# 320 slots an expert, with a half tile that two experts share, and the padding issued by POOL between pairs of heads

## What was changed

An expert has 320 slots: two whole tiles of 128 rows and a half tile of 64. Even experts put the half tile in partitions 0 to 63 and odd ones in 64 to 127, and the weighted halves of two experts go out in one send after the odd one, so a pair of experts takes five sends instead of six. The unused half of the third tile stays zero. The fills move from SyncE's queue to POOL: 20 at the start, then two after each pair of heads.

```diff
-PT = 112
-CAP = CAPT * PT
+HALF_P = P // 2
+CAP = 2 * P + HALF_P
+FILL_P, FILL_T = 80, 4
-FILLS = (6, 14, 6, 14, 6, 12, 6)
+FIRST_FILLS, STEP_FILLS = 20, 2
...
+        def half(k):
+            return slice((k % 2) * HALF_P, (k % 2 + 1) * HALF_P)
+        def used(k):
+            return slice((k % 2) * HALF_P, (k % 2) * HALF_P + CAP)
+        def tile_cols(k, j):
+            at = (j + k % 2) % CAPT * P
+            return slice(at, at + P)
...
-                sp.dma_start(xt[k][0:PT, :, :].rearrange("p t d -> p (t d)"),
-                             routed[bass.ds(row, CAP), :].rearrange("(p t) d -> p (t d)", p=PT)).then_inc(xt_in[k], 16)
+                sp.dma_start(xt[k][:, 0:2, :].rearrange("p t d -> p (t d)"),
+                             routed[bass.ds(row, 2 * P), :].rearrange("(p t) d -> p (t d)", p=P)).then_inc(xt_in[k], 16)
+                sp.dma_start(xt[k][half(k), 2, :], routed[bass.ds(row + 2 * P, HALF_P), :]).then_inc(xt_in[k], 16)
...
+            pool.wait_ge(s_padrow, 1)
+            def fill(first, end):
+                with pool.Fori(first, end) as e:
+                    pool.dma_start(routed[bass.ds(e * REG, CAP), :].rearrange("(p t) d -> p (t d)", p=FILL_P),
+                                 pad_rows[0:FILL_P, :, :].rearrange("p t d -> p (t d)")).then_inc(prefill_done, 16)
+            fill(0, FIRST_FILLS)
...
+            for i, e in enumerate(range(FIRST_FILLS, NE, STEP_FILLS)):
+                pool.wait_ge(s0_done, i + 1)
+                fill(e, e + STEP_FILLS)
             pool.wait_ge(prefill_done, 16 * NE)
...
                 pool.wait_ge(oa_out, q * 4 + k + 1)
-                pool.wait_ge(ob_out, q * 4 + k + 1)
                 carry_wait(pool)
-                for j in range(CAPT):
+                for j in range(2):
...
+                if k % 2 == 1:
+                    pool.wait_ge(ob_out, q * 4 + k + 1)
+                    carry_wait(pool)
+                    pool.indirect_dma_start(
+                        out=pairs, out_offset=bass.IndirectOffsetOnAxis(ap=tok_two[k // 2][:, 0:1], axis=0),
+                        in_=osb_two[k // 2][:, :], in_offset=None, bounds_check=T * TOPK - 1,
+                        oob_is_err=False).then_inc(sent_two[k // 2], 16)
...
-                        last = pe.transpose(ps_tx[c][:, j * PT:(j + 1) * PT], xt[k][0:PT, j, c * P:(c + 1) * P],
-                                            ident[0:PT, 0:PT])
+                        last = pe.transpose(ps_tx[c][:, tile_cols(k, j)], xt[k][:, j, c * P:(c + 1) * P], ident)
...
                     if n >= 4:
                         dve.wait_ge(sent[k], earlier_sends(q))
+                        if k % 2 == 0:
+                            dve.wait_ge(sent_two[k // 2], q * 16)
...
+                    dve.tensor_copy(tok[k][:, :], places[:, :, bass.ds(e + IXC, 1)].rearrange("p j o -> p (j o)"))
+                    dve.tensor_copy(tok_two[k // 2][half(k), :], rest_places[:, bass.ds(e + IXC, 1)])
...
+                    dve.tensor_scalar(osb_two[kk // 2][half(kk), :], ps_ob[kk % 2][half(kk), 0:D],
+                                      wgt[kk][half(kk), 2:3], None, ALU.mult).then_inc(ob_out, 1)
```

More of the change, by code:

```diff
@@ L83, in program @@
         bos = sb("bos", [P, D])
-        pad_rows = sb("pad_rows", [P, CAPT, RW])
+        pad_rows = sb("pad_rows", [P, FILL_T, RW])
         xall = sb("xall", [P, NT, D])
@@ L127, in program @@
         xT = sb("xT", [P, DC, P])
-        tok = [sb(f"tok{i}", [P, CAPT], i32) for i in range(4)]
+        tok = [sb(f"tok{i}", [P, 2], i32) for i in range(4)]
+        tok_two = [sb(f"tok_two{i}", [P, 1], i32) for i in range(2)]
         wgt = [sb(f"wgt{i}", [P, CAPT]) for i in range(4)]
@@ L146, in program @@
                                      for n in ("wq", "wk", "wv")]
-            gt = qkp[1][:, :, :].bitcast(fp32).rearrange("p v c -> p (v c)")[:, 0:NE * OVT].rearrange("p (e o) -> p e o", o=OVT)
             xnT = [esb(f"xnT_{v}", [P, DC, SEQ], fp32r) for v in ("hi", "lo")]
@@ L154, in program @@
             pt = [[esb(f"pt{h}_{i}", [P, 3 * P]) for i in range(PAIRS)] for h in range(2)]
+            gt = esb("gt", [P, NE, OVT])
         whi = [sb(f"whi{i}", [P, WW], fp32r) for i in range(4)]
@@ L160, in program @@
         xhi, xlo = ([sb(f"x{n}{i}", [P, DC, CAP], fp32r) for i in range(2)] for n in ("hi", "lo"))
-        hhi, hlo = ([sb(f"h{n}{i}", [P, CAP], fp32r) for i in range(2)] for n in ("hi", "lo"))
+        hhi, hlo = ([sb(f"h{n}{i}", [P, CAPT * P], fp32r) for i in range(2)] for n in ("hi", "lo"))
         sg = [sb(f"sg{i}", [P, CAP]) for i in range(2)]
         hT = [sb(f"hT{i}", [P, CAP]) for i in range(2)]
-        osb = [sb(f"osb{i}", [P, CAPT, D]) for i in range(4)]
+        osb = [sb(f"osb{i}", [P, 2, D]) for i in range(4)]
+        osb_two = [sb(f"osb_two{i}", [P, D]) for i in range(2)]
         psum_k = [sb(f"pair_sum{i}", [P, D]) for i in range(2)]
@@ L205, in program @@
         oa_ps, ob_ps, oa_out, ob_out = sem("oa_ps"), sem("ob_ps"), sem("oa_out"), sem("ob_out")
-        sent, tw_ready = [sem(f"sent{i}") for i in range(4)], sem("tw_ready")
+        sent, sent_two = [sem(f"sent{i}") for i in range(4)], [sem(f"sent_two{i}") for i in range(2)]
+        tw_ready, spare_zero = sem("tw_ready"), sem("spare_zero")
         v_pad, v_ld, v_tx, v_xT, v_gu, v_sg, v_h = (sem("v_" + n) for n in ("pad", "ld", "tx", "xT", "gu", "sg", "h"))
@@ L254, in earlier_sends @@
         def earlier_sends(q):
-            return q * (16 * CAPT)
+            return q * (16 * 2)
+        def half(k):
[5 more added lines that the diff above has]
+            return slice(at, at + P)
         def unit(b, s):
@@ L275, in _ @@
             sp.dma_start(xall[:, QT:NT, :], x[SEQ:T, :].rearrange("(t p) d -> p t d", p=P)).then_inc(s_xrest, 16)
[L276 to L282, removed]
             def held(s, value):
@@ L307, in stacks @@
                                      parts[i, v, heads].rearrange("h d t -> d h t")).then_inc(stacks_in[half], 16)
-            firsts, peeled = [sum(FILLS[:i]) for i in range(len(FILLS))], len(FILLS) // 2
-            fill(0, FILLS[0])
             parts_out(0)
@@ L313, in _ @@
             stacks(0, 1)
[L314 to L320, removed]
+            with sp.Fori(0, NB - 1) as b:
                 parts_out(b + 1)
@@ L377, in _ @@
                 sp.wait_ge(sent[k], earlier_sends(NE // 4))
+            for done in sent_two:
+                sp.wait_ge(done, 16 * (NE // 4))
             def pairs_in(t):
@@ L427, in send @@
                 pool.wait_ge(oa_out, q * 4 + k + 1)
-                pool.wait_ge(ob_out, q * 4 + k + 1)
                 carry_wait(pool)
-                for j in range(CAPT):
+                for j in range(2):
                     pool.indirect_dma_start(
-                        out=pairs, out_offset=bass.IndirectOffsetOnAxis(ap=tok[k][0:PT, j:j + 1], axis=0),
-                        in_=osb[k][0:PT, j, :], in_offset=None, bounds_check=T * TOPK - 1,
+                        out=pairs, out_offset=bass.IndirectOffsetOnAxis(ap=tok[k][:, j:j + 1], axis=0),
+                        in_=osb[k][:, j, :], in_offset=None, bounds_check=T * TOPK - 1,
                         oob_is_err=False).then_inc(sent[k], 16)
+                if k % 2 == 1:
[5 more added lines that the diff above has]
+                        oob_is_err=False).then_inc(sent_two[k // 2], 16)
             order = list(reversed(range(TOPK)))
@@ L664, in turn @@
             def turn(q, k):
-                pe.wait_ge(xt_in[k], (q + 1) * 16)
+                pe.wait_ge(xt_in[k], (q + 1) * 32)
                 for c in range(DC):
@@ L670, in turn @@
                     for j in range(CAPT):
-                        last = pe.transpose(ps_tx[c][:, j * PT:(j + 1) * PT], xt[k][0:PT, j, c * P:(c + 1) * P],
-                                            ident[0:PT, 0:PT])
+                        last = pe.transpose(ps_tx[c][:, tile_cols(k, j)], xt[k][:, j, c * P:(c + 1) * P], ident)
                     last.then_inc(tx_ps[c], 1)
+            pe.wait_ge(spare_zero, 1)
             turn(0, 0)
@@ L698, in expert @@
                     for j in range(CAPT):
-                        dst = ps_oa[kk % 2][0:PT, j * D:(j + 1) * D] if j < 2 else ps_ob[kk % 2][0:PT, 0:D]
+                        dst = ps_oa[kk % 2][:, j * D:(j + 1) * D] if j < 2 else ps_ob[kk % 2][:, 0:D]
                         o = split_product(dst, lambda c: (slice(None), slice(DC * 2 * INTER, WW)),
-                                          lambda c: (slice(None), slice(j * PT, (j + 1) * PT)),
+                                          lambda c: (slice(None), tile_cols(kk, j)),
                                           (whi[kk], wlo[kk]), (hhi[kk % 2], hlo[kk % 2]), 1, swap=True)
@@ L832, in x_out @@
                     wait(act, u_ps, q * 4 + (k - 1))
-                    act.copy(xhi[k % 2][:, c, :], ps_tx[c][:, 0:CAP]).then_inc(xh_ready[c], 1)
```

(32 more changed lines are left out.)

## The program it belongs to

```python
x = L0_attn_x                                     # (8, 256, 256)
x = x + attn(layernorm(x), wq, bq, wk, bk, wv, bv, wo, bo)   # causal, 16 heads
h = layernorm(x).reshape(-1, 256)
probs = softmax(h @ gate_w.T)                     # 64 experts
topk_w, topk_idx = top_k(probs, 8)
combine = (one_hot(topk_idx, 64) * topk_w[..., None]).sum(axis=1)
for e in range(64):
    g, u = h @ w13[e][:128].T, h @ w13[e][128:].T
    out += combine[:, e, None] * ((silu(g) * u) @ w2[e].T)
x = x + out.reshape(x.shape)
```

## The kernel as it stood

| stretch (us) | what runs | PE busy | DVE busy | ACT busy | POOL busy | DMA share |
|---|---|---|---|---|---|---|
| 0 to 50 | attention, with fills | 22.69 | 23.07 | 17.28 | 20.70 | 0.98 |
| 50 to 100 | attention, with fills | 37.37 | 28.60 | 32.33 | 0.00 | 0.99 |
| 100 to 150 | attention, with fills | 33.69 | 27.77 | 26.04 | 0.00 | 1.04 |
| 200 to 250 | attention, with scatters | 42.90 | 38.98 | 40.59 | 27.50 | 0.78 |
| 450 to 500 | expert loop | 45.82 | 38.87 | 37.42 | 39.02 | 0.88 |
| 625 to 671 | sum of the pairs | 0.00 | 34.11 | 0.00 | 0.00 | 0.84 |

### One profiled run, no edit

The page is one execution under the profiler, slowest core; times in us unless marked ns, Lnnn a source line. Parts: engine busy times, 40 slices in busy tenths (PEclk is TensorE's granted clock), DMA queues, the critical chain, the costliest instruction groups (busy, mean ns, idle before and its releaser), DMA issues.

```text
span 670.6 us, 13357 instructions
## 1 busy us (share of the span) xinstructions
PE 463.7 (69%) x3577; PEld 423.2 (63%) x3577; DVE 456.6 (68%) x1262; ACT 383.2 (57%) x1159; POOL 353.0 (53%) x338
## 2 busy tenths in 40 slices
PE   2377956768879798762299897899899789861000
PEld 1276846657768686641299897798889788850000
DVE  5345654848887878667378777687778777751877
ACT  2265754748778687641278776677678677730000
POOL 6320000007766446377777787877777777773000
PEclk9867877979898998885599999989899999995555
DMA  8999999999787879263699897888888788834996
GB/s 278 233 325 264 308 337 245 390 247 240 216 218 207 169 215 165 97 240 130 223 313 294 273 289 247 259 273 275 266 277 294 251 268 282 273 116 184 387 351 235
DMA packets 74560, 170.23 MB, mean 254 GB/s; under 512 B 12841, under 2 KB 38876, under 8 KB 72480
## 3 DMA queue, kind: packets, MB, share of 16 engines
q1 hardware_dynamic: 57072, 129.97, 65.7%
q0 software_dynamic: 17456, 39.89, 17.8%
HBM read 89.00 MB, written 86.17 MB: 261 GB/s over the span
## 4 chain that ended last, share of the span: by engine, by line
DMA 30%; issue 10%; DVE 9%; PE 7%; POOL 5%; ACT 2%; POOLq 1%; SPq 0%; DVEq 0%; ACTq 0%
DMA pairs<-osb,tok 23%; POOL pairs L431 4%; DMA rows<-pairs 3%; DMA xall<-pairs 2%; PE bank L661 2%; ACT pr L779 2%; POOL routed L422 1%; PE bank L511 1%; DVE osb L1157 1%; DVE xlo L1122 1%; DVE nm L989 1%; PE bank L671 1%; DMA routed<-rows,slots 1%; DVE wlo L1127 1%; PE bank L555 1%
## 5 line engine op out<-in xcount | busy, mean ns | idle before, releaser
L431 POOL DMA_INDIRECT pairs<-osb,tok x192 | 205.8, 1072 | 58.5 <-issue 55.8
L422 POOL DMA_INDIRECT routed<-rows,slots x128 | 125.5, 981 | 182.7 <-DMA routed<-pad_rows 113.4
L779 ACT ACTIVATE pr<-bank,nm 128x256 f32<-128x256 f32 (+1 forms) x256 | 103.9, 417 | 84.6 <-DVE nm L989 83.0
L989 DVE TENSOR_REDUCE nm<-bank 128x2 f32<-128x512 f32 x64 | 44.1, 690 | 70.5 <-PE bank L530 69.7
L661 PE MATMUL bank<-xhi,whi 128*128 128x336 f32 x256 | 88.2, 344 | 0.0
L661 PE MATMUL bank<-xhi,wlo 128*128 128x336 f32 x256 | 82.6, 323 | 0.0
L661 PE MATMUL bank<-xlo,whi 128*128 128x336 f32 x256 | 82.5, 322 | 0.0
L671 PE MATMUL bank<-cst,xt 112*128 112x112 f32 x384 | 51.3, 272 | 45.0 <-DVE xlo L1122 25.0
L671 PEld LDWEIGHTS bank<-cst,xt 112*128 112x128 f32 x384 | 41.2, 147 | 51.8 <-DVE xlo L1122 26.6
L856 ACT CAST hhi<-hT 128x336 fp32r<-128x336 f32 x64 | 30.3, 473 | 62.6 <-DVE hT L1141 60.0
L1122 DVE TENSOR_TENSOR xlo<-bank,xhi 128x336 fp32r<-128x336 f32 x128 | 58.6, 498 | 10.4 <-ACT xhi L833 10.3
(11 more groups left out here) (168 smaller groups left out, 1239.8 us busy)
## 6 DMA issues: line engine op xcount, KB each, us to landing
routed<-pad_rows SPq DMA_DIRECT2D x64, 462.0 KB, 11.4
xt<-routed SPq DMA_DIRECT2D x64, 462.0 KB, 4.6
wexp<-experts_dram SPq DMA_DIRECT2D x65, 384.0 KB, 3.6
xall<-pairs SPq DMA_DIRECT2D x8, 1024.0 KB, 7.0
rows<-pairs SPq DMA_DIRECT2D x8, 1024.0 KB, 7.2
q_stack<-parts SPq DMA_DIRECT2D x48, 128.0 KB
k_stack<-parts SPq DMA_DIRECT2D x48, 128.0 KB
parts<-q_parts SPq DMA_DIRECT2D x8, 512.0 KB, 4.7
```

Of the source, the lines that this page charges most:

```text
L422: pool.indirect_dma_start(out=routed, out_offset=bass.IndirectOffsetOnAxis(ap=slots[:, t, k:k + 1], axis=0), in_=rows[:, t, :], in_offset= ...
L431: pool.indirect_dma_start(out=pairs, out_offset=bass.IndirectOffsetOnAxis(ap=tok[k][0:PT, j:j + 1], axis=0), in_=osb[k][0:PT, j, :], in_of ...
L779: last = act.activation(dst[s % 2][:, h, :], src[:, h * n:(h + 1) * n], ACT.Exp, bias=nm[:, s % 2, maxima + h:maxima + h + 1], scale=1.0, ...
L989: dve.reduce_max(nm[:, s % 2, 0:2], ps_s1[s % 2][:, :].rearrange("p (h k) -> p h k", h=2), axis=AX.X, negate=True).then_inc(nm1_ready, 1)
```

## Measured

Run time went up by 4.1%.

The kernel takes 695.48 us after the change (693.04 to 699.85, 4 runs) against 666.39 us before: ratio 1.0414, 95% interval 1.0358 to 1.047. The profiled execution's span is 698.2 us, 27.6 us longer than that of before.

What follows compares the result with a forecast made beforehand. The prediction took POOL's sends to bound the expert loop, TensorE close behind, and full DMA the attention stage. From 665 us: minus 12 loop, minus 3 backlog, minus 6 attention, plus 15 overflow, giving 659 us, range 640 to 684.

Steps and rivals of the forecast that it cites:

- loads of the stacks no longer queue behind 14 fills: minus 6: Attention stage, DMA full for 150 us: smaller fills and stack loads no longer queued behind fills save 6 us.
- a twentieth fewer bytes: Attention stage: the fills shrink by a twentieth of their 29.6 MB, counted within the minus 6 us.
- The overflow term, "plus 15": After the expert loop: sixteen slots fewer push likeliest one more expert over, adding one overflow tile in series, 15 us.
- minus the 3 of backlog: End of the expert loop: the overflow tile no longer waits for POOL's backlog, saving 3 us.
- The loop's number: Expert loop: goes from 266 to about 254 us, minus 12 us.
- POOL's sends cease to be the limit: Expert loop: 160 sends remain, 219 us of POOL or 3.4 us an expert, so POOL no longer limits.
- the shared tile's send sets 4.0: Expert loop: the shared half tile's chain of places, send and landing takes about 8 us for two experts, 4.0 each.

## Looking back

### Why the prediction was wrong

**The main cause.** The change moved the 64 fills from SyncE's queue to POOL's, and there they share the DMA engines with the transfers that attention waits for: the parts (a batch's queries and keys, written to HBM) and the stacks (read back from there for the score products). With that move alone the kernel before went from 667.85 to 705.74 us. With the fills put back on SyncE's queue the kernel after went from 695.48 to 668.75 us. In SyncE's queue, parts and stacks wait at most for the fills ahead of them, and those had been placed where the stacks had just been loaded. On two queues both run at once: the first keys' parts took 28.7 us to land against 3.5, and the first scores came at 62.6 us in place of 33.9. Over all batches TensorE waited 78.3 us for stacks, against 31.3. When the loads and POOL's fills were kept apart, parts landed in 3 to 4 us again, TensorE waited 47.2 us for stacks (46.6 with the fills of this shape on SyncE's queue), and the kernel took 677.86 us. Left open is what POOL's issuing costs by itself: between nothing and 9 us, since the kernel with loads and fills kept apart took 9 us more than the one with the fills on SyncE, and its waits for landing are in that.

The page "DMA: Bandwidth & Descriptors" of the Trainium skill, section "SWDGE vs HWDGE vs iDMA", says that the software queue (POOL's) and the hardware queues (SyncE's) feed different queues inside an engine, which it serves in turn. The trace agrees: while the first parts and stacks were under way, from 19 to 52 us, 1334 packets of SyncE's queue went beside 1681 of POOL's, but with 1.30 MB against 7.89 and 12.7% of the engines' time against 83.4%.

**The step that failed: "loads of the stacks no longer queue behind 14 fills: minus 6".** The fills were to shrink and the loads to have a queue of their own, which would shorten attention. The expert loop began 43.4 us later instead. Part of the queueing behind fills was hidden while TensorE worked on the batch before: in the trace of before TensorE waited 2.8, 11.4 and 6.4 us for the stacks of the second to fourth batch. So there was something to gain, but the term put what replaces the queue at nothing. That was not a free path but a small share of the same full engines: after, these waits are 14.7, 16.1 and 9.1 us, and that of the first batch 38.4 in place of 10.8. I had read that the DMA share was 0.98 to 1.04 in these 150 us, and should have asked what a second stream does to a stream on the critical path there. Moving the burst does not mend it: with POOL's first 20 fills held back until the stacks of batch 0 were in, the kernel took 703.69 us, and with POOL issuing bursts of 6, 20, 20 and 18, each behind a batch's stacks, 708.67 us.

**A second miss in the same term: the fills' shape.** I counted a twentieth fewer bytes. Yet 320 rows in 80 partitions of four go slower than 336 rows in 112 of three: with the fills on SyncE's queue the kernel took 668.75 us with the first shape and 654.33 us with the second, and fills moved 283 and 409 GB/s with the DMA engines full in both. The page "SBUF — State Buffer" of the Trainium skill, section "Door 1: The DMA port swizzle", says that DMA bandwidth depends on how many of the 16 SBUF ports the partitions reach. By its map 80 partitions fill eight ports and half of four, which by an estimate from its 436 GB/s gives 272, and 112 partitions give 381 GB/s. The 283 measured lies near the first, but the 409 lies above the second, and the run with 80 partitions also moved 402 GB/s from 40 to 45 us, far above its estimate; the measured rates decide, and they do not follow the map. The packets of 80 partitions are longer too (5.6 KB for 4.2, by the sizes of the fills). That the shape costs 14 us is shown; that the ports are the reason is not.

**The overflow term, "plus 15", was wrong.** I counted on one more expert that leaves rows to a tile of its own behind the loop. There is one overflow tile, as before. No row told how many experts have between 321 and 336 tokens, and I put a likelihood into the sum as if it were a duration. It made the forecast slower by 15 us and hid part of the larger error. The "minus the 3 of backlog" came in part: the overflow tile's send started 0.9 us after its rows were ready in place of 3.0, and from the loop's end to the read of the pairs it is 1.6 us shorter.

**The loop's number was right, its limit only in part.** I forecast minus 12 us, to 254 us, and it is minus 13.4, to 256.2. (4.0 us for each of 64 experts is 256; and I counted from 333 us, while the first transposes of before start at 328.2, so the loop was 269.6 us long and not 266.) I had said that POOL's sends cease to be the limit, at 3.4 us an expert, and that the shared tile's send sets 4.0. VectorE does wait for that send, 24.6 us from 400 to 600 us. But the sends of 128 rows take longer than those of 112, 1190 ns in the mean against 1073 in these 200 us, so with the 0.3 us between them POOL needs 3.7 us an expert. It sends almost without a pause, 154.6 us busy in these 200 us, and from 480 to 520 us the shared tile's transfer is only 9.9% of the chain that ended last. TensorE is close too, busy 139.9 of 150 us from 450 us. So that the number came out so near is in part luck, and no run shows which of the three sets the pace. With the fills on SyncE's queue in the shape of before, the gain of the new slots is what remains: 654.33 us against 668.51, ratio 0.9755 (0.9676 to 0.9833).

**The sum by runs.** New slots minus 14 (668.51 to 654.33), fills in 80 partitions plus 14 (to 668.75), fills on POOL plus 27 (to 695.48): plus 27, beside the 29 measured. This is one order of the steps, and the prices hang on it: with the old slots and shape the move to POOL costs 38 us (667.85 to 705.74), and with the fills on POOL the new slots and shape together give back 10 (705.74 to 695.48).

### What to carry to other kernels

Where the DMA engines are full, as here, a queue in order is a schedule: bulk between the urgent loads of one queue cost less than the same bulk on another engine's queue, which slowed those loads in batch after batch. Before moving it, look at how long the urgent transfers take to land, and not only at how long their queue is. When a tile gets fewer partitions, measure the GB/s of its transfers again; when transfers get fewer and larger, measure what one of them costs its issuer. And price each part of a change that does three things by a run of its own.

### What was not expected of the hardware

On SyncE's queue, fills of 440 KB from 80 partitions moved 269 GB/s from 85 to 100 us with the DMA engines busy at 0.95, where fills of 462 KB from 112 partitions moved 409 from 80 to 90 us at 1.03. Early in a block those of 80 partitions moved as much, 402 from 40 to 45 us; why they fall behind later is open. On POOL's queue the old shape of 112 partitions moved 297 to 315 GB/s from 25 to 45 us, with 1 MB of parts in flight beside it. A landing of 3.5 us became one of 28.7 us beside a second queue: the two parts, 1 MB together, took from 19.2 to 51.7 us to be through, while 20 fills, 9 MB by their sizes, ran on POOL's queue. The transfers of SyncE's queue got 12.7% of the engines' time from 19 to 52 us, and the fills 83.4%, with packets in similar numbers.
